# Adjacency row tile loaded ahead of x, x groups between row tiles, one eager product for each row tile

### What does this kernel compute?

```python
# graph convolution on LayerNorm(x)
adj = adj + eye(N)
d = adj.sum(axis=1) ** -0.5
support = layernorm(x) @ W.T + b
x = x + (d[:, None] * adj * d[None, :]) @ support
# mixture of experts on LayerNorm(x); w1, w2: [16, 128, 256], w3: [16, 256, 128]
probs = softmax(layernorm(x) @ gate_w + gate_b)
top_probs, top_idx = top_k(probs, 2)          # renormalised to sum 1
hidden = silu(x_ @ w1[e]) * (x_ @ w2[e])      # x_ = layernorm(x)
x = x + sum over the two experts of top_prob * (hidden @ w3[e])
```

### What does the change do?

The DMA queue issues row tile k and then group k of x, where before group 0 of x, row tile 0 and the other groups of x came ahead of row tile 1. GpSimd, TensorE, ScalarE and VectorE follow that order: GpSimd adds the diagonal of a tile ahead of the root of the group of x; TensorE transposes row tile 0 first, then transposes group k - 1 and multiplies group k - 2 behind row tile k; ScalarE copies a tile ahead of summing it. From row tile 5 on, TensorE makes one eager product behind each row tile, where it made two behind every second one. VectorE has its first steps in a new order: the sum of tile 2 stands ahead of the first bias addition, and the later ones each stand further back.

```diff
--- before.py
+++ after.py
@@ -378,12 +378,10 @@
                     wait_row_sum(sp, k - RING)
                 sp.dma_start(a_rows[:, u, :], adj[k * P:(k + 1) * P, :]).then_inc(a_loaded[u], 16)
 
-            load_x(0)
-            load_rows(0)
-            for g in range(1, NXG):
-                load_x(g)
-            for k in range(1, NT):
+            for k in range(NT):
                 load_rows(k)
+                if k < NXG:
+                    load_x(k)
 
             sp.wait_ge(consts, NCONST)
             for e in range(E + 1):
@@ -484,12 +482,10 @@
                 nc.gpsimd.tensor_tensor(root[:, 2 * c:2 * c + 2], degree[:, 2 * c:2 * c + 2],
                                         minus_half[:, 0:2], ALU.pow).then_inc(root_ready, 1)
 
-            x_root(0)
-            add_diag(0)
-            for g in range(1, NXG):
-                x_root(g)
-            for k in range(1, 5):
+            for k in range(5):
                 add_diag(k)
+                if k < NXG:
+                    x_root(k)
             for c in range(NPAIR):
                 take_root(c)
                 for k in range(2 * c + 5, min(2 * c + 7, NT)):
@@ -616,20 +612,17 @@
                 if j == NT - 1:
                     mm.then_inc(eager_done, 1)
 
-            support_transpose(0)
-            for k in range(RING):
+            for k in range(NT):
                 transpose_rows(k)
-                if k + 1 < NXG:
-                    support_transpose(k + 1)
-                support_product(k)
-            for k in range(RING, NT):
-                transpose_rows(k)
+                if 2 <= k < NXG + 2:
+                    support_product(k - 2)
+                if 1 <= k < NXG + 1:
+                    support_transpose(k - 1)
                 if k == RING:
                     pe.wait_ge(copied, 2 * EAGER)
-                if k % 2 == 0:
-                    eager(k - RING)
-                    eager(k - RING + 1)
-
+                if k > RING:
+                    eager(k - RING - 1)
+            eager(NT - RING - 1)
 
             def gather(g, lo, hi):
 
@@ -858,13 +851,12 @@
                 nc.scalar.activation(summed_over[:], a_rows[:, k % RING, :], ACT.Copy,
                                      accum_out=row_sum[:, k:k + 1]).then_inc(summed_act, 1)
 
-            copy_xn(0)
             for k in range(NT):
+                copy_rows(k)
+                if 0 < k <= NXG:
+                    copy_xn(k - 1)
                 if k in ACT_SUMS:
                     sum_rows(k)
-                copy_rows(k)
-                if k + 1 < NXG:
-                    copy_xn(k + 1)
 
             def copy_acc(g):
                 act.wait_ge(eager_done, 1)
@@ -971,23 +963,23 @@
                                         dinv[:, pair].unsqueeze(2).to_broadcast([P, 2, D]), ALU.mult).then_inc(scaled_ready, 1)
 
             x_moments(0)
+            normalise_x(0)
             x_moments(1)
-            normalise_x(0)
+            normalise_x(1)
+            sum_rows(2)
+            add_b(0)
             x_moments(2)
-            normalise_x(1)
+            normalise_x(2)
+            add_b(1)
             x_moments(3)
-            normalise_x(2)
-            add_b(0)
             normalise_x(3)
-            add_b(1)
-            sum_rows(2)
             take_degree(0)
+            scale_rows(0)
+            sum_rows(3)
             add_b(2)
-            sum_rows(3)
-            scale_rows(0)
-            add_b(3)
             take_degree(1)
             sum_rows(4)
+            add_b(3)
             scale_rows(1)
             for c in range(2, NPAIR):
                 for k in (2 * c, 2 * c + 1):
```

### What does the profiler show before the change?

How to read it: one execution, slowest core, us unless ns; L and a number is a source line. 1 busy time by engine, 2 the same in 40 slices (tenths; PEclk the granted TensorE clock), 3 DMA queues, 4 the chain that set the end, 5 groups by cost and what they waited for, 6 DMA issues and landing times.

```text
span 232.6 us, 4654 instructions
## 1 busy us (share of the span) xinstructions
PE 191.3 (82%) x1349; PEld 165.1 (71%) x1350; DVE 152.9 (66%) x597; ACT 101.4 (44%) x235; POOL 115.5 (50%) x149
## 2 busy tenths in 40 slices
PE   6699999999999999987972659898989899899100
PEld 6499867677889999976862548786868788687000
DVE  2677959589529685788877516675767767675135
ACT  2198876966311543221013015564646556465000
POOL 4452222232311877868777931565665656566500
PEclk9999999999999999999996758999999999999855
DMA  6998889899739773801011021232332222220088
GB/s 232 372 395 289 323 306 364 335 330 256 82 114 330 212 246 112 251 26 34 24 49 46 23 69 36 72 90 70 87 83 61 78 64 75 59 64 0 0 288 253
DMA packets 29172, 36.04 MB, mean 155 GB/s; under 512 B 3400, under 2 KB 26066, under 8 KB 27108
## 3 DMA queue, kind: packets, MB, share of 16 engines
q1 hardware_dynamic: 26336, 31.53, 43.4%
q0 software_dynamic: 2528, 4.24, 5.6%
q10 hardware_dynamic: 292, 0.07, 0.2%
HBM read 29.42 MB, written 7.39 MB: 158 GB/s over the span
## 4 chain that ended last, share of the span: by engine, by line
PE 69%; DMA 9%; DVE 7%; ACT 5%; POOL 4%; issue 3%; SPq 1%; POOLq 0%
PE two_banks L645 12%; PE two_banks L606 11%; PE bank L801 9%; PE bank L614 5%; PE bank L790 5%; PE two_banks L823 5%; PE two_banks L821 5%; PE two_banks L822 5%; POOL x_sorted L521 3%; PE bank L645 3%; ACT adjT L850 3%; DMA adjT<-y_tokens 3%; DMA x_mid<-in_x 3%; PE two_banks L807 2%; DMA x_sorted<-a_rows,slot 2%
## 5 line engine op out<-in xcount | busy, mean ns | idle before, releaser
L553 POOL DMA_INDIRECT y_tokens<-a_rows,y_dest x47 | 45.6, 971 | 37.2 <-issue 21.4
L521 POOL DMA_INDIRECT x_sorted<-a_rows,slot x32 | 34.7, 1083 | 14.4 <-issue 7.6
L645 PE MATMUL two_banks<-scaled,adjT 128*128 128x128 f32 x320 | 40.3, 279 | 0.0
L645 PEld LDWEIGHTS two_banks<-scaled,adjT 128*128 128x128 f32 x320 | 37.4, 192 | 0.0
L850 ACT COPY adjT<-two_banks 128x1024 f32<-128x1024 f32 x32 | 31.0, 1019 | 9.2 <-PE two_banks L606 9.1
L606 PEld LDWEIGHTS two_banks<-ident,a_rows 128*128 128x128 f32 x256 | 29.9, 146 | 6.5 <-issue 6.4
L606 PE MATMUL two_banks<-ident,a_rows 128*128 128x128 f32 x256 | 32.5, 282 | 1.9 <-ACT adjT L850 1.9
L1180 DVE TENSOR_TENSOR a_rows<-a_rows,two_banks 128x256 f32<-128x256 f32 x47 | 19.8, 421 | 20.4 <-ACT a_rows L912 20.4
L801 PE MATMUL bank<-w_raw,a_rows 128*128 x188 | 29.1, 277 | 0.1
L912 ACT ACTIVATE a_rows<-two_banks 128x256 f32<-128x256 f32 x47 | 18.0, 383 | 22.2 <-PE two_banks L823 22.2
L952 DVE TENSOR_REDUCE row_sum<-a_rows 128x1 f32<-128x2048 f32 x12 | 27.4, 2281 | 0.0
(11 more groups left out here) (134 smaller groups left out, 307.8 us busy)
## 6 DMA issues: line engine op xcount, KB each, us to landing
a_rows<-in_adj SPq DMA_DIRECT2D x16, 1024.0 KB, 5.6
a_rows<-x_sorted SPq DMA_DIRECT2D x47, 65.0 KB, 1.8
w_raw<-in_L_ffn_w SPq DMA_DIRECT2D x6, 384.0 KB, 6.4
w_raw<-in_L_ffn_w SPq DMA_DIRECT2D x2, 768.0 KB, 6.3
adjT<-y_tokens SPq DMA_DIRECT2D x3, 512.0 KB, 5.2
x_sorted<-pad SPq DMA_DIRECT2D x17, 65.0 KB, 5.8
x_mid<-in_x SPq DMA_DIRECT2D x4, 256.0 KB, 6.0
w_raw<-in_L_ffn_w SPq DMA_DIRECT2D x2, 512.0 KB
```

What stands on the lines that cost most here:

```text
L521: nc.gpsimd.indirect_dma_start(x_sorted, bass.IndirectOffsetOnAxis(ap=slot[:, u, k, t:t + 1], axis=0), rows[:, u, t, k, :], None).then_inc ...
L553: nc.gpsimd.indirect_dma_start(y_tokens, bass.IndirectOffsetOnAxis(ap=y_dest[:, u, :].bitcast(U32), axis=0), y_out[:, u, :], None, bounds_ ...
L645: mm = nc.tensor.matmul(acc_bank(g)[:, t * D:(t + 1) * D], blocks[:, first + t, j, :], scaled[:, j, :], start=j == 0, stop=j == NT - 1)
```

### What were the times without the change?

| | before |
|---|---|
| median of 3 runs | 237.38 us (233.66 to 238.42) |
| profiled execution, its own time | 234.31 us |
| its span in the trace | 232.6 us |
| PE busy | 191.3 us (82%) |
| VectorE (DVE) busy | 152.9 us (66%) |
| GpSimd (POOL) busy | 115.5 us (50%) |
| ScalarE (ACT) busy | 101.4 us (44%) |
| chain that ended last | PE 69%, DMA 9%, DVE 7%, ACT 5%, POOL 4%, issue 3% |

### What happened to the run time?

Change in run time: +3.6%.

The changed kernel took 242.07 us (median of 4 runs, 240.32 to 243.91), the kernel before, beside it, 235.53 us (233.66 to 238.42): ratio 1.0358, 95% interval 1.0231 to 1.0484. It is slower by about 6.5 us. The medians are over all runs; the ratios and their intervals leave out runs that are more than 1.5% above the fastest of the same kernel, so 1.0358 rests on 233.66 and 233.69 us of the kernel before, while the two medians give 1.028. The forecast was 235.0 us, in a range from 231.3 to 238.2; it started from 237.38 us, which one more run put at 235.53, so it is a forecast gain of 2.4 us that stands against a loss of 6.5.

The account below looks back on a forecast made before the run. TensorE, ScalarE at first and the ring of loads were taken to bound the first 61 us; of at most about 3.8 us removable, 2.4 was taken: 237.38 - 2.4 gives 235.0 us, range 231.3 to 238.2.

Parts of the forecast that it names:

- forecast gain of 2.4 us: Whole kernel: 2.4 us taken from a possible 2.1 to 3.8, as the last two eager products move behind the last tile.
- the end of this stage: First 61 us, where row tiles are loaded, transposed, copied and summed; TensorE, ScalarE at first and loads run almost without slack.
- the ring of loads: Row-tile loads in the first 61 us: almost without slack; the last tile's load waits for a buffer VectorE has summed.
- 1.8 us of slack at the last tile: Last row tile lands at about 55.6 us and is transposed from 57.42; TensorE can gain this slack too.
- the sum of tile 4 would start at about 26 us: On VectorE, behind the bias addition of group 2: hardly starts before 26 us, against 26.59 before the change.
- the loads come 0.3 to 2 us earlier: Row-tile loads come 0.3 to 2 us earlier; with the slack, TensorE can gain 2.1 to 3.8 us.
- TensorE would start on tile 0 at about 8.2 us: Kernel start: first transpose at about 8.2 us instead of 10.07, removing a 1.9 us wait for normalised x.
- most of 1.9 us of waits for copies: Steady part: TensorE's five waits for ScalarE's copies, 1.9 us in all, mostly go with one eager product behind each tile.
- way to the other side, 240 us: First four tiles: buffers held back 1 us each, loads 4 us behind, about 240 us; slower by over 2%: 0.04.

### Why was the prediction wrong?

The main cause of the 6.5 us: VectorE's new order put the moments of x groups 2 and 3 behind the bias additions of groups 0 and 1. Each bias addition waits for a product of TensorE that itself comes one tile later, and in the program GpSimd takes the root of a group ahead of the diagonal of the next tile. So row tiles 3 and 4 lay in their buffers without a diagonal until 22.00 and 27.62 us, their sums came at 31.03 and 34.09 us (the sum of tile 4 at 26.59 before), their buffers were not free, and the loads fell from 329 to 104 GB/s between 24 and 36 us. Moving only the moments ahead of the first bias addition on VectorE brought 242.07 us back to 238.26. Moving VectorE's sum of tile 3 forward as well gave 237.33, 1.0072 times the kernel before. Moving that sum alone gave 241.81, with the last row tile as late as in the changed kernel. What the later products would have cost with VectorE in its old order was not tried.

Point by point:

- The forecast said that the end of this stage is set by the ring of loads, which has 1.8 us of slack at the last tile, and that a buffer comes free only behind VectorE's sum. That held. The last tile came 6.7 us later (62.40 against 55.65), TensorE began to transpose it 4.95 us later (62.37 against 57.42), which is the 6.75 us less the 1.8 of slack, and the two eager products (products for the first 512 output rows) that the change put behind the last tile, 1.7 us of work, made it 6.7 us again (67.77 against 61.05). The span of the profiled execution grew by 6.2 us.
- It said that the sum of tile 4 would start at about 26 us and the loads come 0.3 to 2 us earlier. This is the step that failed. It started at 34.09, and the longest wait of the DMA queue for a row sum grew from 4.7 to 13.2 us. Only one link was followed for it, the bias addition of group 2 behind its later product (before the change the sum stood behind the additions of both group 2 and group 3). Two links ahead of it were passed over: moments behind a bias addition, and on GpSimd a diagonal behind a root. That path crosses VectorE, GpSimd, TensorE and VectorE again in each turn, and it was walked twice, for groups 2 and 3. Before the change the diagonals of tiles 1 to 4 stood behind the roots too, but all four groups of moments were taken by 13.6 us, ahead of any bias addition.
- It said that TensorE would start on tile 0 at about 8.2 us instead of 10.07. It started at 9.11: the weights for the graph convolution are transposed first, and their wait for the small parameter loads ended at 8.44 instead of 6.97. Why it did is not shown: with the same order of loads it ended at 7.32 in the kernel in which only the moments were moved. This early start, a gain of 1 us, was lost by tile 2, where TensorE waited 1.18 us for ScalarE, which had first summed tile 0 from 13.05 to 15.06.
- It said that most of 1.9 us of waits for copies would be gained by spreading the eager products. With this part alone the kernel took 235.22 us against 235.46, ratio 0.9978 (0.9942 to 1.0015): the term was worth nothing that can be measured. The trace of the kernel that has this part and VectorE's moments and sum of tile 3 moved forward shows why: between 30 and 60 us TensorE waits 0.5 us for copies, where the kernel before waits 1.9, and 1.8 us for row tiles, where that one waits for none. Two eager products moved behind the last tile besides.
- Its way to the other side, 240 us, named later products and ScalarE's later sums as what would hold the buffers back. Some of that is real: the product of group 0 ended at about 18.9 us, against 16.1 before, and lengthened the round trip. ScalarE's sums of tiles 0 and 1 were 1.2 to 1.3 us late (13.05 and 17.23, against 11.71 and 16.02), and in the first 30 us TensorE waited 3.3 us for ScalarE's copies, where it had waited for none. But 2.6 us of that wait were still there with the moments and the sum of tile 3 moved forward, at 237.33 us, so it is VectorE's order that made most of the loss. The time came out 2 us above this path.

GpSimd stood 7.31 us, up to 21.00 us, in front of a root, while row tile 3, whose first half TensorE transposed from 20.31 us on, still had no diagonal: GpSimd did not take the later instruction first. The Trainium skill says the same of three engines ("ScalarE/VectorE/GpSimdE queues are strict FIFO", in "PSUM — Partial Sum Buffer", section "Engine vs sequencer instructions"), and for GpSimd this trace agrees.

What stays open is the last 0.7% with both the moments and the sum of tile 3 moved forward. In that kernel the diagonal of the last row tile is added 0.6 us later than before. TensorE begins to transpose the tile 1.2 us earlier (56.24 against 57.42), as two eager products no longer stand ahead of it, but four follow it where two did, and the products behind them begin 0.9 us later (61.76 against 60.89). The profiled executions are 1.9 us apart (236.23 and 234.31), so another 1 us was lost later. Whether the order of the loads or of ScalarE has a part was not tried apart.

### What carries over to other kernels?

When the order of work is changed on several engines that each run in program order, follow the whole cycle of waits of one tile through all engines, not the one link that looks late: a step that needs only loaded data (here the moments of x) must not stand behind a step that waits for another engine's product. In a ring of buffers like this one the last reader of a buffer can set the load rate, so look for the instruction in front of that reader, and look there at what its engine idles for. A wait removed from the busiest engine was worth nothing here, where that engine then waited for transfers instead.

### What did the runs show of the hardware?

TensorE's granted clock fell early in the changed kernel. The table by windows of that trace, from 9 to 13 us (columns as above):

```profile
9.00:10.00 1.00, 1.00 (x10) 0.90 (x9) 0.48 (x1) 0.43 (x2) 0.90 (x2) 0.93 1.26 407
10.00:11.00 1.00, 1.00 (x6) 1.00 (x6) 1.00 (x5) 0.56 (x1) 0.04 (x1) 0.50 0.96 401
11.00:12.00 1.00, 1.00 (x7) 1.00 (x6) 0.97 (x9) 0.45 (x1) 0.00 (x0) 0.50 0.94 384
12.00:13.00 1.00, 1.00 (x7) 1.00 (x6) 0.16 (x1) 0.86 (x1) 0.76 (x1) 0.50 1.27 382
```

TensorE had stood idle for 1.81 us up to 8.44 us, and from 10 to 13 us it ran at 0.50, the 1.2 GHz level. With the sum of tile 3 alone moved, the idle time was 2.5 us and the 0.50 lasted from 9 to 15 us. With both the moments and that sum moved it was 1.8 us again and the clock stayed at 1.00. So the same order of instructions on TensorE can meet either clock at the start.

The clock column does not tell the whole pace. In the kernel before it reads 1.00 in these microseconds, yet the 16 transposes of row tile 0 took 3.62 us and those of tile 1 only 1.91; with both moves tile 0 took 1.96. The row of the table, then the transposes of tiles 0 and 1 in the kernel before, then those of tile 0 with both moves:

```profile
12.00:13.00 1.00, 1.00 (x7) 1.00 (x6) 1.00 (x7) 1.00 (x1) 0.40 (x1) 1.00 1.04 434
```

```profile
10.98 3.62 PE L606 MATMUL two_banks<-ident,a_rows 128*128 128x128 f32 x16
...
15.91 1.91 PE L606 MATMUL two_banks<-ident,a_rows 128*128 128x128 f32 x16
```

```profile
9.10 1.96 PE L602 MATMUL two_banks<-ident,a_rows 128*128 128x128 f32 x16
```

None of this is the cause of the loss. The kernel before was as slow there as the changed one. The kernel with both moves is ahead by about 1 us in its trace through it (its product of x group 0 starts at 16.88 us, against 17.88), but the runs do not hang on one trace: its ten took 235.99 to 241.19 us, eight of them at most 238.17, and the eight of the two kernels with the late moments 240.32 to 243.91. Nor does the mean granted clock order the times: at 0.936 one run of the kernel before took 235.71 us, one with both moves 237.38 and one with the sum of tile 3 alone moved 241.84.
